# First edge stage of a four-layer graph kernel: one product per chunk over a joint contraction, whole-tile one-hots, and a different share of batches placed by TensorE

### Which function is being tuned?

```python
# first layer: every edge is used in both directions
src_bi = jnp.concatenate([src, tgt], 0)
tgt_bi = jnp.concatenate([tgt, src], 0)
ef_bi = jnp.concatenate([edge_feats, edge_feats], 0)
mi = jnp.concatenate([node_feats[src_bi], node_feats[tgt_bi], ef_bi], 1)
h = jax.nn.relu(_layernorm(mi @ msg_w1 + msg_b1, ln1_g, ln1_b)) @ msg_w2 + msg_b2
agg = jax.ops.segment_sum(h, tgt_bi, num_segments=node_feats.shape[0])
...
# second layer, the part that is read off the same edges
e = beta[0] * edge_weight
seg_max = jax.ops.segment_max(e, src, num_segments=n)
p = jnp.exp(e - seg_max[src])
seg_sum = jax.ops.segment_sum(p, src, num_segments=n)
```

### Which lines change?

Five things are changed in the first edge stage.
- The two products of `pe_C` (edge features with bias, contraction over 65 rows; target one-hot, contraction over 128) become one with a contraction over 128 rows: rows 0 to 63 are the edge features, rows 64 to 126 the one-hot of the target in a window of 63 table rows, row 127 is ones, for the bias. The right side `Wt` holds the weights, the 63 table rows and the bias; the window is loaded for each batch (before, 128 rows for each group).
- `dve_A` makes its one-hots of eight chunks with one instruction each over the whole tile (`eq`, `OL`, `RH`), where it had one instruction for each chunk; the one-hot `hot` is gone, `eq` is used for it.
- All eight row scalings of a batch are one instruction on VectorE (`dve_D`); before, five ran on VectorE and three on ScalarE.
- Every fifth batch (36 in all) is placed by TensorE, where it was every seventh (26). GpSimd scatters 160 batches, where it scattered 170.
- The steps of the placing are spread over half rounds, 14 of them in 20 half rounds, and sit at two places of a round.

```diff
@@ -32,6 +32,7 @@
...
 HALF = ((0, 16), (16, NBLK))
+WIN = 63
...
@@ -221,8 +222,8 @@
...
         idxG = sb("idxG", [NCH], I32)
-        wcol = sb("wcol", [NG])
-        d0I = sb("d0I", [NG], I32)
+        wcol = sb("wcol", [NBAT])
+        d0I = sb("d0I", [NBAT], I32)
         flag = sb("flag", [2], I32)
...
@@ -609,8 +611,8 @@
...
                 e.tensor_copy(flag[:, 1:2], PS[:, 3584:3585]).then_inc(s_dve, 1)
-                center(e, We[0:65, 0:P], P, 65, 2)
-                e.tensor_copy(We[0:65, P:2 * P], We[0:65, 0:P])
+                center(e, We[:, 0:P], P, P, 2)
+                e.tensor_copy(We[:, P:2 * P], We[:, 0:P])
                 with is_unsorted(e, "dve"):
...
@@ -621,12 +623,12 @@
...
                 e.tensor_copy(dstF, dC)
-                e.tensor_copy(d0B, sampB.rearrange("p (g c) -> p g c", c=8)[:, :, 0]).then_inc(own.sem, own.up())
+                e.tensor_copy(d0B, sampB.rearrange("p (b c) -> p b c", c=CB)[:, :, 0]).then_inc(own.sem, own.up())
                 e.wait_ge(own.sem, own.n)
-                e.tensor_tensor(rel, dstF.rearrange("p (g c) -> p g c", c=8), bf(d0B, 8), ALU.subtract
-                                ).then_inc(own.sem, own.up())
+                e.scalar_tensor_tensor(out=rel, in0=dstF.rearrange("p (b c) -> p b c", c=CB), scalar=float(N),
+                                       in1=bf(d0B, CB), op0=ALU.min, op1=ALU.subtract).then_inc(own.sem, own.up())
                 e.wait_ge(own.sem, own.n)
-                e.tensor_scalar(out_w, rel, float(P), None, ALU.is_ge).then_inc(own.sem, own.up())
+                e.tensor_scalar(out_w, rel, float(WIN), None, ALU.is_ge).then_inc(own.sem, own.up())
                 e.wait_ge(own.sem, own.n)
...
@@ -635,9 +637,11 @@
...
                 e.tensor_copy(d0I[:, :], d0B)
-                e.tensor_scalar(small[:, 12, 0:1], pcol[:, :], -float(NPAD), None, ALU.add).then_inc(own.sem, own.up())
+                e.tensor_scalar(small[:, 12, 0:1], pcol[:, :], -float(NPAD + 64 + MID), None, ALU.add)
+                e.tensor_scalar(cols[:, 7:8], pcol[:, :], float(NPAD + 64 + WIN), None, ALU.is_lt
+                                ).then_inc(own.sem, own.up())
                 e.wait_ge(own.sem, own.n)
-                e.tensor_scalar(wcol[:, :], d0B, small[:, 12, 0:1], -float(MID), ALU.add, ALU.add)
+                e.tensor_scalar(wcol[:, :], d0B, small[:, 12, 0:1], cols[:, 7:8], ALU.add, ALU.mult)
                 e.tensor_scalar(srcF[:, :], srcI[:, :], -float(MID), None, ALU.add)
...
@@ -724,12 +729,12 @@
...
                 self.first = 2 * M + 9
+                self.turns = [4 * M * k // 14 for k in range(14)]
                 n2 = n // 2
...
                 self.rest = arena.get(CB * P)
-                self.hot = arena.get(CB, NBLK)
                 self.acc, self.psN = bank(6)[:, 0:self.W], PS[:, 4016:4016 + NBLK]
...
@@ -740,10 +745,12 @@
...
-            def at(self, i):
-
-                s, u = divmod(i - self.first, 2 * self.M)
-                return (s, u) if 0 <= s < self.n // 2 and u < 14 else (None, None)
+            def at(self, t):
+
+                s, u = divmod(t - 2 * self.first, 4 * self.M)
+                if not 0 <= s < self.n // 2 or u not in self.turns:
+                    return None, None
+                return s, self.turns.index(u)
...
@@ -777,10 +784,10 @@
...
-            def dve_onehot(self, e, i):
-
-                s, v = divmod(i + 1 - self.first, 2 * self.M)
-                if not 0 <= s < self.n // 2 or v >= 14 or v % 4 >= 2:
+            def dve_onehot(self, e, t):
+
+                s, v = self.at(t + 1)
+                if s is None or v % 4 >= 2:
                     return
...
@@ -811,10 +818,10 @@
...
-            def dve_flush(self, e, i, accT, zeroed):
-
-                s, v = divmod(i - 2 - self.first, 2 * self.M)
-                if not 0 <= s < self.n // 2 or v % 2 or v >= 14:
+            def dve_flush(self, e, t, accT, zeroed):
+
+                s, v = self.at(t - 1)
+                if s is None or v % 2 == 0:
                     return
...
@@ -826,10 +833,9 @@
...
             NR = 8
-            ND = 3
             NAH = 4
             accT = arena.end(NBLK, P)
-            pk = Spread(7, 26)
+            pk = Spread(5, 36)
             ahead = arena.end(NAH * CB, 2 * P)
...
@@ -898,10 +905,18 @@
...
                     e.wait_ge(OTd.of(0), OTd.at(2 * g - 3))
-                e.dma_start(dR[g % 2], grow(dH, g)).then_inc(ld_d.of(g), 16)
-                v = e.value_load(d0I[0:1, g:g + 1], min_val=0, max_val=NPAD - 1)
-                e.dma_start(Tw[g % 2][:, 0:P], T0[bass.ds(v, P), P:2 * P]).then_inc(ld_t.of(g), 16)
-                e.dma_start(Tw[g % 2][:, P:2 * P], T0[bass.ds(v, P), 0:P]).then_inc(ld_t.of(g), 16)
+                e.dma_start(dR[g % 2][64:P, :], dH[g * GE:(g + 1) * GE].rearrange("(a n) -> a n", a=1).to_broadcast([64, GE])
+                            ).then_inc(ld_d.of(g), 16)
+
+            def sp_near(e, b):
+                if b >= NT:
+                    e.wait_ge(C.of(0), C.at(b - NT))
+                if b == 0:
+                    e.wait_ge(s_wt, 1)
+                w = Wt[b % NT][64:64 + WIN, :]
+                v = e.value_load(d0I[0:1, b:b + 1], min_val=0, max_val=NPAD - 1)
+                e.dma_start(w[:, 0:P], T0[bass.ds(v, WIN), P:2 * P]).then_inc(ld_t.of(b), 16)
+                e.dma_start(w[:, P:2 * P], T0[bass.ds(v, WIN), 0:P]).then_inc(ld_t.of(b), 16)
...
@@ -959,6 +974,8 @@
...
                         sp_rows(e, i // 2)
+                    if i < NBAT:
+                        sp_near(e, i)
                     if i < NBAT and i % 2:
...
@@ -986,7 +1003,6 @@
...
                 e.wait_ge(D.of(0), D.at(b))
-                e.wait_ge(Da.of(0), Da.at(b))
                 t = Gs[b % NR]
...
@@ -1010,15 +1026,13 @@
...
                     e.wait_ge(ld_e.of(g), ld_e.at(g))
-                    e.wait_ge(ld_t.of(g), ld_t.at(g))
+                e.wait_ge(ld_t.of(b), ld_t.at(b))
                 e.wait_ge(OTd.of(0), OTd.at(b))
...
                 for c in range(CB):
-                    e.matmul(psC[:, c * 2 * P:(c + 1) * 2 * P], eT[g % 2][0:65, h0 + c * P:h0 + (c + 1) * P],
-                             We[0:65, :], start=True, stop=False)
-                    ins = e.matmul(psC[:, c * 2 * P:(c + 1) * 2 * P], OT[b % 2][:, c * P:(c + 1) * P], Tw[g % 2],
-                                   start=False, stop=True)
+                    ins = e.matmul(psC[:, c * 2 * P:(c + 1) * 2 * P], eT[g % 2][:, h0 + c * P:h0 + (c + 1) * P], Wt[b % NT],
+                                   start=True, stop=True)
                 ins.then_inc(C.of(0), 1)
...
@@ -1042,7 +1056,7 @@
...
                     for c in range(CB):
-                        ins = e.matmul(pk.psN, OL[:, pk.by_pe[j] % 2 * CB + c, :], pk.hot[:, c, :], start=(c == 0),
+                        ins = e.matmul(pk.psN, OL[:, pk.by_pe[j] % 2 * CB + c, :], eq[:, pk.by_pe[j] % 2 * CB + c, :], start=(c == 0),
                                        stop=(c == CB - 1))
...
@@ -1062,13 +1076,14 @@
...
                         pe_B(e, i - 7)
+                    pk.pe_step(e, 2 * i)
                     if 0 <= i - 2 < NBAT:
...
                         pe_SS(e, i - 7)
-                    pk.pe_step(e, i)
+                    pk.pe_step(e, 2 * i + 1)
...
@@ -1157,31 +1172,21 @@
...
                 t = Gs[b % NR].rearrange("p c (h f) -> p (c h) f", h=2)
-                for k in range(C2 - ND):
-                    ins = e.tensor_scalar(t[:, k, :], t[:, k, :], rst[g % 3][:, o + k:o + k + 1], None, ALU.mult)
-                ins.then_inc(D.of(0), 1)
+                e.tensor_tensor(t, t, bf(rst[g % 3][:, o:o + C2], P), ALU.mult).then_inc(D.of(0), 1)
...
                 e.tensor_scalar(fst, cs[g % 4], 1.5, None, ALU.is_lt).then_inc(A1.of(0), 1)
-                for c in range(C2):
-                    k = C2 * g + c
-                    e.tensor_scalar(OL[:, c, :], iotaf[:, :], loF[:, k:k + 1], None, ALU.is_equal)
+                e.tensor_tensor(eq, bc(iotaf[:, 0:NBLK], C2), bf(hiF[:, C2 * g:C2 * g + C2], NBLK), ALU.is_equal)
+                e.tensor_tensor(OL, bc(iotaf[:, :], C2), bf(loF[:, C2 * g:C2 * g + C2], P), ALU.is_equal)
                 e.wait_ge(A1.of(0), A1.at(2 * g))
...
                 e.wait_ge(A1.of(0), A1.at(2 * g + 1))
-                for c in range(C2):
-                    k = C2 * g + c
-                    ins = e.scalar_tensor_tensor(out=RH[:, c, :, :], in0=bc(iotaf[:, 0:NBLK], 2), scalar=hiF[:, k:k + 1],
-                                                 in1=bf(first[:, c, :], NBLK), op0=ALU.is_equal, op1=ALU.mult)
-                j = pk.of_group(g)
-                if j is not None:
-                    for c in range(CB):
-                        k = CB * pk.by_pe[j] + c
-                        ins = e.tensor_scalar(pk.hot[:, c, :], iotaf[:, 0:NBLK], hiF[:, k:k + 1], None, ALU.is_equal)
```

(62 more changed lines are left out.)

### Where does the old version spend its time?

The page is one execution under the profiler, slowest core; times in us unless marked ns, Lnnn a source line. Parts: engine busy times, 40 slices in busy tenths (PEclk is TensorE's granted clock), DMA queues, the critical chain, the costliest instruction groups (busy, mean ns, idle before and its releaser), DMA issues.

```text
span 6203.1 us, 94648 instructions
## 1 busy us (share of the span) xinstructions
PE 4961.6 (80%) x27053; PEld 3512.8 (57%) x27130; DVE 4605.7 (74%) x13376; ACT 3623.9 (58%) x12260; POOL 4068.4 (66%) x3716
## 2 busy tenths in 40 slices
PE   4899999999999999578787863777777765888885
PEld 3777777777778777445454532555454452444443
DVE  4999999899999999567777764666666664666665
ACT  4777777777777777156666642555555543444442
POOL 4788888788888887366666645655665616666663
PEclk6888889989998889788888876888988987998997
DMA  5867777776666666346665634555555523444442
GB/s 195 152 158 174 177 179 180 175 177 160 157 156 154 156 154 124 83 133 175 166 166 164 171 111 132 171 167 165 169 171 166 167 63 107 134 136 132 133 135 86
DMA packets 636916, 935.13 MB, mean 151 GB/s; under 512 B 105224, under 2 KB 346114, under 8 KB 635730
## 3 DMA queue, kind: packets, MB, share of 16 engines
q1 hardware_dynamic: 416690, 580.51, 30.1%
q0 software_dynamic: 219680, 348.31, 27.4%
HBM read 613.49 MB, written 314.95 MB: 150 GB/s over the span
## 4 chain that ended last, share of the span: by engine, by line
DVE 34%; PE 30%; another core or an unknown queue 14%; issue 10%; ACT 7%; POOL 4%; DMA 1%; DVEq 1%; SPq 0%; ACTq 0%; POOLq 0%
PE PS L2607 5%; PE PS L1974 4%; PE PS L2313 3%; DVE arena L1854 3%; DVE arena L1774 3%; PE PS L1749 3%; DVE arena L1205 2%; DVE arena L1098 2%; ACT arena L2380 2%; POOL tab L1405 2%; DVE arena L1078 2%; DVE arena L1161 2%; DVE arena L1170 2%; DVE arena L1145 2%
## 5 line engine op out<-in xcount | busy, mean ns | idle before, releaser
L1787 POOL DMA_INDIRECT arena<-T,srcI x2112 | 2019.0, 956 | 1380.1 <-issue 552.4
L1774 DVE TENSOR_TENSOR_SCAN arena<-arena,PS 128x512 f32<-128x512 bf16 x588 | 750.1, 1276 | 759.6 <-remote 521.8
L1405 POOL DMA_INDIRECT tab<-arena x680 | 1115.7, 1641 | 250.0 <-issue 201.5
L1758 ACT ACTIVATE arena<-PS 128x512 f32<-128x512 f32 x588 | 347.9, 592 | 1228.3 <-remote 809.4
L1429 POOL DMA_INDIRECT arena<-T,srcI x784 | 810.1, 1033 | 288.6 <-issue 232.4
L1854 DVE TENSOR_SCALAR arena<-PS,nodeid 128x512 bf16<-128x512 f32 x908 | 628.1, 740 | 106.5 <-remote 54.1
L2607 PE MATMUL PS<-arena 128*128 128x512 bf16 x2323 | 606.0, 409 | 79.1 <-issue 42.9
L1974 PE MATMUL PS<-arena 128*128 128x396 bf16 x2800 | 590.6, 368 | 56.9 <-issue 49.6
L1749 PE MATMUL PS<-ident,arena 128*128 128x128 f32 x2352 | 399.5, 294 | 204.7 <-ACT arena L1758 112.3
L809 PE MATMUL PS<-arena 128*128 128x448 bf16 x2184 | 556.5, 416 | 2.5 <-issue 1.7
L1018 PE MATMUL PS<-We,arena 65*128 65x256 f32 x1568 | 489.1, 394 | 78.5 <-issue 44.8
(11 more groups left out here) (321 smaller groups left out, 11204.9 us busy)
## 6 DMA issues: line engine op xcount, KB each, us to landing
H<-arena SPq DMA_DIRECT2D x784, 256.0 KB
arena<-keepR SPq DMA_DIRECT2D x294, 256.0 KB
arena<-wF SPq DMA_DIRECT2D x98, 512.0 KB
arena<-T,srcI POOLq DMA_INDIRECT x2896
arena<-in_ea64T SPq DMA_DIRECT2D x98, 256.0 KB
arena<-sH SPq DMA_DIRECT2D x98, 256.0 KB
arena<-dH SPq DMA_DIRECT2D x98, 256.0 KB
arena<-S SPq DMA_DIRECT2D x98, 256.0 KB
```

The lines of the kernel that those rows point to most:

```text
L1405: e.indirect_dma_start(out=tabs[k % KT], out_offset=at_rows(iA[b % 10][:, c:c + 1]), in_=X2[n % 3][:, c, :], in_offset=None, compute_op=AL ...
L1774: ins = e.tensor_tensor_scan(s[b % n][:, h, :], kR[g % 6][:, h0:h0 + CB * P], src[h], s[(b - 1) % n][:, h, CB * P - 1:CB * P] if b else in ...
L1787: e.indirect_dma_start(out=dst[:, c, :], out_offset=None, in_=T_tab, in_offset=at_rows(srcI[:, CB * b + c:CB * b + c + 1])).then_inc(gs.of ...
```

### How fast was the old version?

| | |
|---|---|
| time, median of 3 runs (lowest to highest) | 6180.44 us (6177.3 to 6204.85) |
| the profiled execution: time, span | 6205.12 us, 6203.1 us |
| TensorE / VectorE / ScalarE / GpSimd busy, whole span | 80% / 74% / 58% / 66% |
| the same in 800 us of the first edge stage (400 to 1200 us), in us | 757.88 / 739.07 / 598.09 / 647.68 |
| granted TensorE clock in that stretch, as a fraction of full speed | 0.89 |
| DMA share in that stretch | 0.74 |
| VectorE scans in that stretch (one a batch) | 65, and 66 additions of the gathered rows: 66 batches, 12.1 us each |

### Did it help?

New time over old: 1.0137, so slower.

| | before | changed |
|---|---|---|
| time, median of 8 runs each | 6190.31 us | 6274.35 us |
| ratio, 95% interval | | 1.0137 [1.0123, 1.0152] |
| the profiled execution's span | 6203.1 us | 6288.2 us |

The change makes the kernel slower by 84 us.

The account below looks back on a forecast made before the run. GpSimd was taken to bound the first edge stage, with TensorE and VectorE staying below it. 6180 us less 79 us for 40 scatters gave 6101 us; forecast 6100 us, range 6045 to 6150 us.

Parts of the forecast that it names:

- what bounded the kernel before: First edge stage: GpSimd's scatters, gathers and the gaps before them fill 801.4 us of the 800 us shown, stopping for no other engine.
- 40 scatters fewer are 79 us less: GpSimd, first edge stage: 10 batches with 4 scatters each are taken away, at 1.97 us a scatter; gathers stay.
- occasional long indirect DMAs: GpSimd: if these and the gaps shrink with fewer short VectorE instructions, a little more time comes back; no size given.
- VectorE stays below, with 734 of 775 us: First edge stage: VectorE's work changes by about -5 us to some 734 us, against 775 us of GpSimd for the same batches.
- Two terms: VectorE: chunkwise one-hots lose 53.9 + 49.7 us, whole-tile ones add 64; placing adds 17 us of one-hots and 17 estimated.
- the scaling, which it put at about nothing: VectorE, row scaling of a batch: claimed to add about nothing to VectorE's work.
- TensorE no longer matters: First edge stage: merged product drops 158.7 us, more placed batches add 77 us; net -82 us on TensorE.
- The rival that was named: VectorE's innermost-broadcast operands at half rate: about 13.2 us a batch, kernel about 6400 us; slower by over 0.5% had chance 0.06.

### Why was the prediction wrong?

The prediction was 6100 us, faster by 1.3%, and the kernel became slower by 1.37% [1.23%, 1.52%], 84 us.

**Main cause: two things that the sum left out.** The first is waiting. The new placing makes VectorE stop, early in its round, for a step at the end of TensorE's, and with that one flush (the addition of a finished piece) moved later in VectorE's order, and nothing else, the changed kernel went from 1.0120 [1.0078, 1.0162] to 1.0012 [0.9996, 1.0029] of the time of the kernel before. The second is the length of GpSimd's instructions. Of the 79 us that GpSimd was to save 65 did not come, because VectorE's new whole-tile instructions make each of GpSimd's indirect DMAs longer: its busy time is 1924.2 us with 1,424 of them where it was 1925.8 us with 1,464. With the old placing kept, these instructions alone make the kernel slower by 0.7%.

**Right: what bounded the kernel before.** The prediction said that GpSimd, busy or in its gaps for 801.4 us of the 800 between 400 and 1200 us, bounds the stage. The kernel before with the merged product alone supports it: TensorE lost 14% of its work in the stage, VectorE gained 2%, GpSimd stayed back-to-back but for one wait of 2.5 us, and the time stayed, 0.9997 [0.9981, 1.0013].

**Wrong step: 40 scatters fewer are 79 us less.** This took the length of the instructions from before as fixed. The scatter went from 1641 to 1683 ns and the gather from 1033 to 1081 ns, on 640 and 784 of them 27 + 38 = 65 us; what was left of the 79 us was 14. The prediction did speak of occasional long indirect DMAs, but expected them to shrink with fewer short VectorE instructions; they grew. One place where this is to be seen, GpSimd's instructions first and then VectorE's (start, length, line):

```profile
927.21 1.58 POOL L1405 DMA_INDIRECT tab<-arena  x1 [0.30 <-issue]
929.10 1.80 POOL L1429 DMA_INDIRECT arena<-T,srcI  x1 [0.31 <-issue]
```

```profile
928.82 1.22 DVE L1175 TENSOR_TENSOR arena<-arena 128x1024 f32<-128x1024 f32 x1
...
930.30 1.22 DVE L1182 TENSOR_TENSOR arena<-iotaf,loF 128x1024 f32<-128x1024 f32 x1
```

A gather whose usual length is 0.99 us takes 1.80 us. It starts inside the scaling (L1175), which runs to 930.04, and it is still there when the whole-tile one-hot (L1182) starts. Both have two inputs in SBUF. Over 1,900 us of the stage (400 to 2300 us), the time of GpSimd's instructions above 1.58 us (scatter) and 0.985 us (gather) is, computed from the traces and put down to the longest VectorE instruction beside each (cases, mean):

| | sum above the usual length | beside the scaling | beside the whole-tile one-hot L1182 |
|---|---|---|---|
| before | 72.8 us | 98 at 0.02 us (chunks) | |
| merged product alone | 42.3 us | 88 at 0.03 us (chunks) | |
| new placing alone | 50.4 us | 80 at 0.04 us (chunks) | |
| changed | 116.2 us | 165 at 0.14 us | 56 at 0.46 us |
| changed, with the old placing | 114.9 us | 200 at 0.16 us | 20 at 0.32 us |
| changed, three of eight scalings on ScalarE | 91.3 us | 115 at 0.05 us (640 elements) | 97 at 0.28 us |

The two right columns are rough: where two VectorE instructions lie beside one DMA the longer is named, and the scan of 1.27 us so takes cases of the one-hot. The sums do not depend on that. They are 42 to 73 us in the kernels with an instruction for each chunk and 102 to 117 us in those with whole tiles (102.4 in the changed kernel once more), with either placing, so neither the placing nor the merged product makes the DMAs long.

With the old placing put back and the whole-tile instructions kept, GpSimd was back-to-back at 12.34 us a batch and the kernel took 1.0069 [1.0050, 1.0089] of the time before; with the whole-tile instructions gone as well, 12.08 us and 0.9997. That pair shows the part of the whole-tile instructions, 0.7%, the scaling on VectorE alone among them. With three of the eight scalings back on ScalarE the sum above fell from 116.2 to 91.3 us, so the scaling has a part in it; the one-hots were not put back by themselves. The Trainium skill has a rule for this in SBUF — State Buffer, section Who interferes with whom: a VectorE instruction with two SBUF inputs contends with a GpSimd instruction that reads SBUF, through a shared read interface. The trace agrees as far as these lengths go. The same section of the Trainium skill infers that such an instruction does not hold up the making of DMA descriptors; here GpSimd's indirect DMAs, which also read their row numbers from SBUF, do become longer, and the measurement decides for this kernel.

**Wrong step: VectorE stays below, with 734 of 775 us.** Its work was to fall by 5 us in the 800 us and rose instead from 11.31 to 11.44 us a batch, 26 us in the stage. Two terms were about as forecast: the whole-tile one-hots gave back 0.65 us a batch, and the placing's one-hots (0.31), flushes (0.13) and cuts (0.07) took 0.51 together where the sum had 34 us in the stretch, 0.52 a batch. What the sum lacked is the target one-hot, 0.17 us a batch more (549 ns where it was 500, and no longer overlapping the instruction before it), and the scaling, which it put at about nothing, 0.09. The larger error is in the waits: they are not slack that other work can fill. VectorE stood idle 0.85 us a batch before, and 46 of the 61 us in the 800 stood before the same-source tables (`dve_S1`), which wait for TensorE's sums of equal sources: the trace puts 15.4 us of it down to them, 25.4 to no known engine. The prediction set its busy time against GpSimd's total and took this idle time as free. In the changed kernel it is 1.20 us. Busy time and waits together are the stage, 11.44 + 1.20 = 12.64 us.

**Wrong step: TensorE no longer matters.** Its busy time fell by 10% in the 800 us (7% a batch, 11.50 to 10.69 us), and it still decides when VectorE may go on, by the moment at which one step is done. Two waits of the changed kernel, VectorE and then what GpSimd was doing (start, length, line, idle time before):

```profile
918.29 1.20 DVE L1093 TENSOR_TENSOR arena<-arena,PS 128x1024 f32<-128x1024 f32 x1
924.27 0.62 DVE L831 TENSOR_TENSOR arena<-arena,PS 128x448 f32<-128x448 f32 x1 [4.78 <-PE PS L816]
```

```profile
915.90 1.30 POOL L1429 DMA_INDIRECT arena<-T,srcI  x1 [0.30 <-issue]
920.86 1.58 POOL L1405 DMA_INDIRECT tab<-arena  x1 [3.66 <-ACT arena L1325]
```

VectorE wants the piece of a step that stands last in TensorE's round, directly at the start of its own next round, and stops 4.78 us for it. Behind it in its order stand the same-source tables (`dve_S1`) that TensorE, ScalarE and at last GpSimd need. GpSimd, which hardly waited before, stops 3.66 us in the same round for ScalarE's copy, and over the 800 us it waits 43.8 us so. That the stops at the flush make that copy late is shown by moving the flush; the way from one to the other is argued from the order of the instructions. With this flush moved behind the tables, VectorE's idle time fell from 1.20 to 0.70 us a batch, its busy time stayed, GpSimd ran back-to-back, and the kernel took 1.0012 [0.9996, 1.0029] of the time before. ScalarE's waits for the transposes, which themselves wait for VectorE, fell from 74.4 to 29.2 us in the 800, while those for TensorE's sums of equal sources stayed (85.8 and 85.5 us); that speaks against TensorE's own order of steps and sums as what held GpSimd up. With three scalings back on ScalarE instead, which had 4.3 us a batch idle, it took 0.9975 [0.9956, 0.9994]. With both it took 0.9954 [0.9932, 0.9977], at 12.04 us a batch of which GpSimd is busy or in its fixed gaps for 11.8; GpSimd is then nearly the floor again.

**The rival that was named did not happen.** Operands broadcast along the innermost axis run at the usual rate: the scaling of 1,024 elements took 1220 ns, the addition of the same size with one input in PSUM 1202 ns.

**What the placing costs by itself.** In the kernel before, with the new placing alone, the time was 1.0270 [1.0251, 1.0289]: VectorE had 0.44 us a batch more to do and 0.44 us more waiting, and GpSimd waited 100.9 us of 800 for ScalarE. The other parts of the change win back about half of that loss. How it divides between the larger share of batches and the two places of the steps is not shown.

**Open.** In the round of the step in half round 18 VectorE waited up to 8.1 us, and the trace does not say what TensorE did. VectorE, then TensorE, around one of these waits:

```profile
893.17 0.16 DVE L1169 TENSOR_SCALAR arena<-arena 128x4 f32<-128x4 f32 x1
900.10 0.62 DVE L831 TENSOR_TENSOR arena<-arena,PS 128x448 f32<-128x448 f32 x1 [6.76 <-remote]
```

```profile
889.86 2.43 PE L816 MATMUL PS<-arena 128*128 128x448 bf16 x12
...
906.20 1.12 PE L1009 MATMUL PS<-ident,arena 128*128 128x128 f32 x4 [11.08 <-DVE arena L1212]
```

The step's matmuls (L816) are on record as done by 892.3 us, but the update of the semaphore that VectorE waits for stands at 900.07 us, and the wait is put down to no known engine. By its records TensorE then stood idle for 11.08 us before its next transposes. By the semaphores it did not: the updates of the two products behind the step stand at 903.03 and 903.13 us, 8 to 9 us after their records end, so its idle time was about 3 us, and between 892.50 us, the update of the transposes ahead of the step, and 900.07 us it finished nothing but the step. Why the step took that long is not shown. The same wait fell from 4.7 to 0.8 us on average with the first flush of a round moved, which did not touch it; why is not shown either.

### What carries over to other kernels?

When an engine is back-to-back, taking instructions from it saves their time only if the rest keep their length: look at what new instructions run beside them, above all VectorE instructions with two inputs in SBUF beside GpSimd's indirect DMAs. When two engines hand work to each other in a fixed order, compare busy time plus waits and not busy time alone, and place a wait for the other engine behind the work that others are waiting for. A total that falls (TensorE's by 10%) says nothing about when its last piece is ready.

### What was not expected of the hardware?

- GpSimd's indirect DMAs were longer beside VectorE's whole-tile instructions with two inputs in SBUF: by 0.14 us on average beside the scaling, 0.46 us beside the one-hot, and 0.8 us in the case shown, on a usual length of 0.99 us for a gather and 1.58 us for a scatter.
- The target one-hot on 64 partitions with two operations took 549 ns for 512 elements; on 128 partitions with one operation it took 500 ns.
- After one of TensorE's steps the semaphore updates of three groups of matmuls in a row came 8 to 9 us after the ends of their records (892.3 against 900.07 us for the step).
- The kernel before took 6190 us in one session and 6130 us in two others, 1% apart, while the ratio of the changed kernel to it was 1.0137 and 1.0120.
